# Quantised tiles stored to DRAM as rows, and transposed by the transfers that load the feed-forward operands

**Profiler page.** One profiled execution on the slowest core, in us unless ns is written; L12 is line 12 of the kernel. 1 busy time (PEld: TensorE's weight loads), 2 busy tenths in 40 slices (PEclk: granted clock), 3 DMA queues, 4 the chain that ended last, 5 costly groups with the idle time before them and its releaser, 6 DMA issues.

```text
span 2470.6 us, 40426 instructions; the slowest of 8 cores (2447.5 to 2470.6 us)
## 1 busy us (share of the span) xinstructions
PE 2254.0 (91%) x12264; PEld 922.1 (37%) x12264; DVE 2124.6 (86%) x2532; ACT 1522.3 (62%) x1842; POOL 4.2 (0%) x20
## 2 busy tenths in 40 slices
PE   3789999999999999989998968999999999999996
PEld 2333333333333333322322223444444444444443
DVE  6688999889889999989999238999999999999986
ACT  0446788899889999988998933333333333333332
POOL 0000000000000000000000000000000000000000
PEclk9889999999999999999999988999999999999998
DMA  7432223232232223243222315343333333333322
GB/s 174 126 75 72 73 72 91 74 88 68 78 91 78 73 76 84 76 134 118 79 77 74 99 39 154 87 98 80 98 90 86 90 84 92 84 83 92 83 75 75
DMA packets 215598, 218.69 MB, mean 89 GB/s; under 512 B 157792, under 2 KB 161888, under 8 KB 214240
## 3 DMA queue, kind: packets, MB, share of 16 engines
q1 hardware_dynamic: 214944, 216.06, 32.7%
q10 hardware_dynamic: 448, 0.03, 0.0%
HBM read 141.59 MB, written 45.88 MB: 76 GB/s over the span
## 4 chain that ended last, share of the span: by engine, by line
DVE 38%; PE 33%; issue 17%; DMA 7%; ACT 4%; DVEq 1%; SPq 1%; POOL 0%; ACTq 0%; POOLq 0%
PE ps_o L1532 7%; PE ps_o L1476 6%; PE ps_o L1534 5%; DVE hm L1189 4%; DVE hg L1214 4%; PE ps_a L1515 4%; DVE hu L1202 4%; DVE hg L1200 4%; PE ps_b L1515 3%; DMA rb<-rr_s 3%; ACT expb L1333 2%; DMA rr_s<-rr 2%; PE ps_o L1580 2%; DVE hm L1194 2%; DVE qt L1121 1%
## 5 line engine op out<-in xcount | busy, mean ns | idle before, releaser
L1333 ACT ACTIVATE expb<-ps_a,nbias 128x1024 bf16<-128x1024 f32 x576 | 617.4, 1072 | 97.5 <-PE ps_a L1515 37.0
L1333 ACT ACTIVATE expb<-ps_b,nbias 128x1024 bf16<-128x1024 f32 (+1 forms) x576 | 589.7, 1024 | 61.4 <-PE ps_b L1515 25.3
L1532 PE MATMUL ps_o<-expb,VhX 128*128 128x512 bf16 (+3 forms) x1152 | 430.9, 375 | 24.1 <-DVE U L1053 21.8
L1534 PE MATMUL ps_o<-expb,VhX 128*128 128x512 bf16 (+3 forms) x1152 | 421.2, 368 | 0.0
L1563 PE MATMUL ps_b<-wg_sb,xqF 128*128 128x512 bf16 (+1 forms) x768 | 283.6, 370 | 45.3 <-ACT hu L1374 45.3
L1580 PE MATMUL ps_o<-wd_sb,hqT 128*128 128x512 bf16 x1408 | 310.4, 380 | 13.3 <-DMA hqT<-hq 13.3
L1563 PE MATMUL ps_a<-wg_sb,xqF 128*128 128x512 bf16 (+1 forms) x768 | 278.7, 363 | 7.4 <-ACT hu L1374 7.3
L1566 PE MATMUL ps_b<-wu_sb,xqF 128*128 128x512 bf16 (+1 forms) x768 | 283.6, 370 | 0.0
L1566 PE MATMUL ps_a<-wu_sb,xqF 128*128 128x512 bf16 (+1 forms) x768 | 278.7, 363 | 0.0
L1515 PE MATMUL ps_a<-QT,KT 64*128 64x512 bf16 (+1 forms) x1152 | 220.7, 378 | 15.1 <-ACT expb L1333 9.6
L1515 PE MATMUL ps_b<-QT,KT 64*128 64x512 bf16 (+2 forms) x1152 | 213.6, 366 | 10.7 <-ACT expb L1333 6.0
(11 more groups left out here) (128 smaller groups left out, 3131.4 us busy)
## 6 DMA issues: line engine op xcount, KB each, us to landing
x_t<-L_attn_x SPq DMA_DIRECT2D x32, 512.0 KB, 4.9
rb<-rr_s SPq DMA_DIRECT2D x128, 128.0 KB, 4.0
xr<-L_attn_x SPq DMA_DIRECT2D x32, 512.0 KB, 4.4
out<-g_sb SPq DMA_DIRECT2D x32, 512.0 KB, 3.1
qv<-L_ffn_w_gate SPq DMA_DIRECT2D x22, 512.0 KB, 4.2
qv<-L_ffn_w_up SPq DMA_DIRECT2D x22, 512.0 KB, 4.7
qv<-L_ffn_w_down SPq DMA_DIRECT2D x16, 704.0 KB, 5.1
xv<-L_attn_x SPq DMA_DIRECT2D x20, 512.0 KB, 4.5
```

The source lines that it names most:

```text
L1333: ac.activation(expb[:, e % NB, :, j0:512], simp[:, :, j0:512], AF.Exp, bias=nbias[:, s % 2, w:w + 1]).then_inc(ex_ac, 1)
L1532: pe.matmul(ao0[:, j0:512], VhX[:, k, 0:128], expb[:, e % NB, 0, j0:512], start=(k == 0), stop=(k == kvmax - 1), skip_group_check=True)
L1534: pe.matmul(ao1[:, j0:512], VhX[:, k, 64:192], expb[:, e % NB, 1, j0:512], start=(k == 0), stop=(k == kvmax - 1), skip_group_check=True).t ...
```

**Old kernel.**

| | before |
|---|---|
| median of 3 runs | 2473.65 us (2471.23 to 2475.07) |
| its runs | 2475.07, 2473.65 and 2471.23 us |
| span of the profiled execution (slowest core) | 2470.6 us; cores 2447.5 to 2470.6 us |
| PE busy | 2254.0 us, 91% |
| DVE busy | 2124.6 us, 86% |
| ACT busy | 1522.3 us, 62% |
| DMA queue of SyncE | 214944 packets, 216.06 MB, 32.7% of the 16 engines' span |

**Computes.**

```python
xn = layernorm(x)
# attention: s
xl = layernorm(xn) * ln_g + ln_b
q = xl @ w_q.T; k, v = split(xl @ w_kv.T)          # 16 heads of q, one of k and v
s = layernorm(softmax(causal(q k^T)) v @ w_out.T) * lno_g + lno_b
# feed-forward: g
def fp4_quant_dequant(x):                           # blocks of 16 along the last dim
    scale = max(|xb|) / 6
    return grid[searchsorted(mid, |xb / scale|)] * sign(xb) * scale
gate = Q(xn) @ Q(w_gate).T; up = Q(xn) @ Q(w_up).T  # w_gate, w_up: [2816, 1024]
h = silu(gate) * up
g = silu(Q(h) @ Q(w_down).T)                        # w_down: [1024, 2816]
out = x + s * g
```

**Modification.** The quantised tile is stored as it is, rows on partitions, straight from qo. The loads of the feed-forward operands are transposing transfers: one per 128 rows of w_gate and w_up (22 each, 128x1024), one per 128 rows of w_down (8, 128x2816), one per tile of x. The transposes on TensorE, the copies from PSUM and the tile stg as a staging buffer are gone (its space stays allocated under the name spare, so that the layout is the same). The last operation of a call on a buffer of qo now waits for the store of two calls ago instead of for its transposes. The plan is made anew without these jobs. The parts of the diff that change only the plan's bookkeeping are cut.

```diff
@@ -372,20 +362,16 @@
             c = calls[qc]
             if qi == 0 and at("dq", qc) > t:
                 return None
-            if qi == NQOPS - 1 and (job_at("pe", "QT", qc - 2, 0) > t if qc >= 2 else
+            if qi == NQOPS - 1 and (at("sto", qc - 2) > t if qc >= 2 else
                                     job_at("pe", "WO", 16) > t):
-                return None
-            if qi == NQOPS - 1 and qc >= 2 and calls[qc - 2][0] == "d" and \
-                    job_at("pe", "QT", qc - 2, 1) > t:
                 return None
             ve.append(("q", qc, qi))
             d = qcost(c, qi)
             qi += 1
             if qi == NQOPS:
                 done[("q", qc)] = t + d + .1
-                qts.append(("QT", qc, 0))
-                if c[0] == "d":
-                    qts.append(("QT", qc, 1))
+                spev.append((t + d, ("qs", qc)))
+                done[("sto", qc)] = t + d + 4.
                 if qc + 2 < len(calls):
                     spev.append((t + d, ("q", qc + 2)))
                     done[("dq", qc + 2)] = t + d + 5.
@@ -449,10 +434,10 @@
     wd_d = din("L0_ffn_w_down", [C, J])
     out_d = nc.dram_tensor("out", [T, C], F32, kind="ExternalOutput").ap()
 
-    wqgT_s = dint("wqgT_s", [128, NJT, NCC, 128], BF16)
-    wquT_s = dint("wquT_s", [128, NJT, NCC, 128], BF16)
-    wqdT_s = dint("wqdT_s", [128, NCC, NJT, 128], BF16)
-    xqT_s = dint("xqT_s", [T // 128, 128, NCC, 128], BF16)
+    wqg_s = dint("wqg_s", [J, C], BF16)
+    wqu_s = dint("wqu_s", [J, C], BF16)
+    wqd_s = dint("wqd_s", [C, J], BF16)
+    xq_s = dint("xq_s", [T, C], BF16)
     s_s = dint("s_s", [T, C], BF16)
     kvb_s = dint("kvb_s", [128, 1], F32)
     rr_s = dint("rr_s", [2, 2, 512], F32)
@@ -727,18 +706,14 @@
                     sp.dma_start(out=dst[:, :1024],
                                  in_=base[sl(kind[1]), :]).then_inc(d_q[c % 2], 16)
 
-            def store_q(n):
-                c, g = jobs[n][1], jobs[n][2]
-                kind, m = calls[c], qjobs[n]
-                c0, nch = call_chunks(kind, g)
+            def store_q(c):
+                kind = calls[c]
+                dst = {"g": wqg_s, "u": wqu_s, "x": xq_s, "d": wqd_s}[kind[0]][sl(kind[1]), :]
                 if kind[0] == "d":
-                    dst = wqdT_s[:, kind[1], 11 * kind[2] + c0:11 * kind[2] + c0 + nch, :]
-                elif kind[0] == "x":
-                    dst = xqT_s[kind[1]]
-                else:
-                    dst = {"g": wqgT_s, "u": wquT_s}[kind[0]][:, kind[1], :, :]
-                sp.wait_ge(bg_ve, n + 1)
-                sp.dma_start(out=dst, in_=stg[:, m % 2, 0:nch, :]).then_inc(o_q[m % 2], 16)
+                    dst = wqd_s[sl(kind[1]), sl(kind[2], JH)]
+                sp.wait_ge(q_ve, c + 1)
+                sp.dma_start(out=dst, in_=qo[:, c % 2, 0:call_len(kind)]
+                             ).then_inc(o_q[c % 2], 16)
 
             def store_s(gt):
                 sp.wait_ge(st_ve, gt + 1)
@@ -754,19 +729,17 @@
                 j0, nj = units[i]
                 if i == 0:
                     sp.wait_ge(bg_ve, job_of[("G3", NS - 1)] + 1)
-                    n = 2 + 2 * NJT
-                    if name == "wu":
-                        n = len(qjobs)
-                        sp.wait_ge(bg_ve, job_of_qs[n - 1] + 1)
+                    n = 2 + 2 * NJT if name == "wg" else len(calls)
                     for b in range(2):
                         sp.wait_ge(o_q[b], 16 * ((n + 1 - b) // 2))
                     if name == "wg":
                         for t in range(2):
-                            sp.dma_start(out=xqF[:, t, :, :],
-                                         in_=xqT_s[t]).then_inc(d_xqF[t], 16)
-                dst, src = (wg_sb, wqgT_s) if name == "wg" else (wu_sb, wquT_s)
-                sp.dma_start(out=dst[:, j0:j0 + nj, :, :],
-                             in_=src[:, j0:j0 + nj, :, :]).then_inc(d_wgu[i], 16)
+                            sp.dma_start_transpose(out=xqF[:, t, :, :],
+                                                   in_=xq_s[sl(t), :]).then_inc(d_xqF[t], 16)
+                dst, src = (wg_sb, wqg_s) if name == "wg" else (wu_sb, wqu_s)
+                for jt in range(j0, j0 + nj):
+                    sp.dma_start_transpose(out=dst[:, jt, :, :],
+                                           in_=src[sl(jt), :]).then_inc(d_wgu[i], 16)
 
             def spread_sums(n):
 
@@ -851,7 +824,8 @@
                                            in_=xqo[:]).then_inc(d_xT[t % 2], 16)
                 else:
                     sp.wait_ge(gu_pe, 6 * (t - 1))
-                    sp.dma_start(out=xqF[:, t % 2, :, :], in_=xqT_s[t]).then_inc(d_xT[t % 2], 16)
+                    sp.dma_start_transpose(out=xqF[:, t % 2, :, :],
+                                           in_=xq_s[sl(t), :]).then_inc(d_xT[t % 2], 16)
 
             def store_out(t):
                 sp.wait_ge(fin_ve, t + 1)
@@ -865,7 +839,9 @@
             sp.wait_ge(bg_ve, len(jobs))
             sp.wait_ge(aon_ve, 8 * NS)
             sp.wait_ge(st_ve, NT)
-            sp.dma_start(out=wd_sb[:], in_=wqdT_s[:, :, :, :]).then_inc(d_wd, 16)
+            for i in range(NCC):
+                sp.dma_start_transpose(out=wd_sb[:, i, :, :],
+                                       in_=wqd_s[sl(i), :]).then_inc(d_wd, 16)
             for i in range(2):
                 sp.wait_ge(o_s[i], 16 * NT // 2)
             load_xs(0)
@@ -1006,13 +982,6 @@
                     if gt >= 2 and hf == 0:
                         ve.wait_ge(st_ve, gt - 1)
                     ve.tensor_copy(ot[:, gt % 2, sl(hf, 512)], bank).then_inc(bg_ve, 1)
-                elif kind == "QT":
-                    c, g = job[1], job[2]
-                    m = qjobs[n]
-                    nch = call_chunks(calls[c], g)[1]
-                    if m >= 2:
-                        ve.wait_ge(o_q[m % 2], 16 * (m // 2))
-                    ve.tensor_copy(stg[:, m % 2, 0:nch, :], tr[:, 0:nch, :]).then_inc(bg_ve, 1)
 
             def out_stats(gt):
 
@@ -1128,9 +1097,7 @@
 
                         ve.wait_ge(bg_pe, job_of[("WO", 16)] + 1)
                     else:
-
-                        g = 1 if calls[c - 2][0] == "d" else 0
-                        ve.wait_ge(bg_pe, job_of[("QT", c - 2, g)] + 1)
+                        ve.wait_ge(o_q[c % 2], 16 * (c // 2))
                     ve.tensor_tensor(blk(o), blk(cc),
                                      dqs.unsqueeze(2).broadcast_to([128, nb, 16]),
                                      ALU.mult).then_inc(q_ve, 1)
@@ -1450,25 +1417,19 @@
                 bank = bgp[:, n % 2, :]
                 trb = bank.bitcast(BF16)
                 bg_waits(n, p)
-                if kind in ("NT", "WQ", "WO", "QT"):
+                if kind in ("NT", "WQ", "WO"):
                     i = job[1]
-                    c0, nch = 0, 8
                     if kind == "NT":
                         src = xnl_t[:, i % 2, :]
                         pe.wait_ge(ap_ve, i + 1)
                     elif kind == "WQ":
                         src = cslot(i)
                         pe.wait_ge(wc_ve, i + 1)
-                    elif kind == "WO":
+                    else:
                         src = cslot(i)
                         pe.wait_ge(wo_ac, i - 8)
-                    else:
-                        src = qo[:, i % 2, :]
-                        c0, nch = call_chunks(calls[i], job[2])
-                        pe.wait_ge(q_ve, i + 1)
-                    lo, hi = (0, 4) if p == 0 else (4, nch)
-                    for ch in range(lo, hi):
-                        r = pe.transpose(trb[:, sl(ch)], src[:, sl(c0 + ch)], identb[:])
+                    for ch in range(4 * p, 4 * p + 4):
+                        r = pe.transpose(trb[:, sl(ch)], src[:, sl(ch)], identb[:])
                     if p == 1:
                         r.then_inc(bg_pe, 1)
                 elif kind in ("K", "QP", "OP"):
@@ -1554,7 +1515,7 @@
                     pe.wait_ge(d_xT[t % 2], 16 * (t // 2))
                 if t == 0:
 
-                    pe.wait_ge(d_wgu[i], 32)
+                    pe.wait_ge(d_wgu[i], 32 * nj)
                     pe.wait_ge(ex_ac, NE)
                 if n >= 2:
                     pe.wait_ge(sg_ac, n - 1)
@@ -1570,7 +1531,7 @@
 
             def down(t):
                 if t == 0:
-                    pe.wait_ge(d_wd, 16)
+                    pe.wait_ge(d_wd, 16 * NCC)
                     pe.wait_ge(aon_ve, 8 * NS)
                 else:
                     pe.wait_ge(gate_ac, t)
```

More of the change, by code:

```diff
@@ L52 @@
 PIECES = {"NT": 2, "WQ": 2, "WO": 2, "K": 4, "QP": 4, "V": 2, "G1": 3, "G2": 1, "G3": 1,
-          "OP": 4, "QT": 2}
+          "OP": 4}
 PECOST = {"NT": .27, "WQ": .27, "WO": .27, "K": .43, "QP": .43, "V": .6, "G1": .6,
-          "G2": .15, "G3": .15, "OP": .43, "QT": .27}
+          "G2": .15, "G3": .15, "OP": .43}
 EVCOST = {"NT": .8, "WQ": .8, "WO": .8, "K": 1.3, "QP": 1.3, "V": .5, "G1": .9, "G2": .6,
```

(29 more changed lines are left out.)

**After the run.** Change in run time: +1.1%.

The kernel became slower. In the first comparison it took 2504.91 us as the median of 4 runs (2491.36 to 2635.17) against 2474.36 us before; because the granted clock of one die was lower in some runs, all ratios here leave the slow ones out: 1.0111, 95% interval 1.0085 to 1.0138, some 27 us. A later comparison, on a chip where the kernel before took 2465.55 us, gave 1.0107 (1.0089 to 1.0126). The profiled execution took 2491.36 us, with a span of 2489.8 us.

What follows compares the result with a forecast made beforehand. TensorE was taken to pace from 185 to 500 us and ScalarE most steps later. From 2474 us, 27 us gained (16 and 11) and 4 us added for the down weights gave 2451 us, range 2430 to 2474.

Steps and rivals of the forecast that it cites:

- TensorE paces from 185 to 500 us, so its quarter of the transposes returns whole, 16 us: Early attention, 185 to 500 us: TensorE, busy 306 of 315 us, paces; its quarter of removed transposes returns about 16 us.
- Later a quarter of the remaining 45 us comes back, 11 us: Attention after 500 us: ScalarE's exponentials pace most steps, so of the remaining 45 us of transposes 11 us return.
- VectorE at 90% is not the limit, its 55 us become idle time: Quantisation beside attention: the 88 removed evictions, 55 us of VectorE, mostly become idle time, since VectorE does not limit.
- The gate and up loads run under attention: Gate and up weights: their transposing transfers run under attention; no time charged.
- The down weights are 16 issues of 1.39 us and cost 4 us: Feed-forward start: eight 128x2816 transposes, 16 issues of 1.39 us, take 22 us; up to some 25 us hide, 4 us charged.
- The way to a slower kernel that was named: Attention returns only 5 us; down weights take 112 us, holding h transposes some 60 us extra: about 2530 us; slower 0.10.
- the slack: Feed-forward start: up to some 25 us hide between the first h transpose, 1502.2 us, and first down projection, 1527.3 us.

**Why the prediction was wrong.**

The main cause of the measured 27 us is in two parts, and a third that should have outweighed them is missing. In a series of runs on one chip, loads that transpose, in place of plain ones of the same rows, cost 0.5% or 14 us: with each engine's list kept as before, only the transposes and evictions taken out, the kernel took 1.0045 of the time before with transposing loads and 0.9994 with plain ones. The order that the plan made without the transposes cost another 0.3% or 10 us: with plain loads it took 1.0028, against 0.9994 in the order of before. And the removed work was worth nothing that can be measured: that same 0.9994 (0.9975 to 1.0013) is the time of the kernel with the order of before and plain loads, though TensorE had lost 61 us of work and VectorE 55 us. The two prices add up to 0.9% of the 1.1%; the rest lies within the intervals. Held against the change itself, which was not run in that series, the loads come to 0.8% and the order to 0.7%.

- "TensorE paces from 185 to 500 us, so its quarter of the transposes returns whole, 16 us": the step that failed first. A busy share of 97% was read as pacing. VectorE copies the attention output of each of the 64 pairs out of PSUM, and copy 31 shows how far attention is: it came at 514.0 us before, 514.1 us after, and 515.5 and 514.5 us with the old order (transposing and plain loads). What TensorE no longer did there, it waited: over attention its waits for these copies grew from 15 us to 29 us with the old order and plain loads, though the copies were hardly later after the matmuls that they need (51 against 49 us of delay in sum). In 22 of 37 pairs before, transposes had stood exactly where TensorE waits for the copy. The quarter was wrong too: only 120 of the 624 transposes, 12 us, lay before 512 us.
- "Later a quarter of the remaining 45 us comes back, 11 us": it did not. Only in the last eight pairs, with the old order kept, was there a gain: 264 us instead of 270 us. The opposite test points the same way: 25 us of matmuls put into the change cost nothing in its waits and about 5 us elsewhere, a difference that the scatter of the runs nearly covers. At that rate, an estimate, all 61 us would be worth some 12 us; taking them out, with the order kept and plain loads, gave 6 us at most by the interval.
- "VectorE at 90% is not the limit, its 55 us become idle time": the first half is what misled. VectorE's list is where the longest waits of TensorE are made: TensorE waits for the copy of each pair, which stands in that list behind quantisation and behind a normalisation that waits for a transfer. The freed time did not become harmless idleness. With the old order, VectorE's waits for the reciprocals' way through DRAM grew from 20 to 40 us; with the new order the plan filled it with quantisation, which ended 45 us earlier to no one's use, while the copies came later (delays of 75 instead of 49 us in sum) and attention took 15 us longer.
- The remade order was not in the forecast at all, a term put at nothing. The forecast took away durations from a list, and the change replaced the list. The plan's own model of the engines sees the new order 15 us ahead; the chip had it 15 us behind.
- "The gate and up loads run under attention", at no charge: mis-sized. Four transposing issues in a row held the one queue for up to 8.8 us, the reciprocals of pair 51 (their sums inverted, on their way to DRAM) left 9 us late, and the stage of the gate loads took 4.5 us longer in the change and none longer with plain loads (251.5 against 251.0 us). Core by core, the transposing loads cost that stage about 5 us in either order: 254.9 against 250.3 us in the new one, 255.6 against 250.8 us in the old one.
- "The down weights are 16 issues of 1.39 us and cost 4 us": the mechanism was right, queue time ahead of the h transposes, but an issue of 2816 columns took 4.0 us, not 2.8 us, 32.9 us in all instead of 22; the first down matmul came 7.7 us later after the first gate matmul instead of 4.
- The way to a slower kernel that was named, ScalarE pacing so that the work returns only 5 us, and slow transposes from DRAM, had the size of the first part nearly right (nothing) but not its reason: ScalarE too is busy less after the change (263 instead of 273 of 300 us from 800 us on) and waits for TensorE. Its second part was in the right direction and far too large: 8 us beyond the slack, not 60 us.

The Trainium skill, on its page "Advanced Engine Details and Errata", section "X-Bar Transpose (TRN2)", says that "TRN2 transpose DMAs are as fast as regular DMAs". This case does not agree for loads from DRAM: the down weights had landed 22.5 us after their issue as one plain transfer and 24.7 us after the first issue as eight plain ones, but 35.1 us after it as eight transposes, the last of which was issued 28.9 us after the first.

What stays open: which of the many moves in the new order makes the copies late was not isolated, and what paces the stretch from 185 to 500 us, if not TensorE, is read from the waits and was not tested by speeding it up. By the ratios plain loads gain the changed kernel 20 us, by the traces 4 us: the plain loads were run in another series, where the kernel before took 8 us longer and where the change was not run, so that difference is not settled.

**What to carry to other kernels.**

Where several engines follow fixed lists and wait for each other, a busy share of 97% does not say that an engine paces; look for who idles, and for what, at the places where one list waits for another, and price removed work by a run that removes it alone, with the order kept. When a planner makes the order, taking work from its input makes two changes, less work and a new order, and the new order has to be judged on the chip. The transposing loads were dearer on their issuing queue than plain ones of the same rows (33 against 6 us for the down weights), so small transfers with a latency that matters should not stand behind a row of them.

**What the runs showed of the hardware.**

- A transposing load from DRAM held the queue of SyncE for 1.3 to 1.4 us (medians) at 128x1024, at most 5.1 us, and for 3.4 to 5.2 us at 128x2816. Plain issues of the same 128x2816 took 0.3 to 1.6 us.
- The granted clock mostly fell to the lower of its two levels (1.2 against 2.4 GHz) around the copies that TensorE waits for: 81 of 104 falls during attention came within 3 us after the start of a copy. In the case shown TensorE had waited 2.31 us, and its matmuls of 512 columns then took 0.63 instead of 0.38 us. The Trainium skill, "TensorE: Matmul & The Clock Gate", Part 1, names these two rates for a busy and an idle array; the clock records here agree, with full and half clock as their only levels.
- Work taken out of TensorE did not end its waits earlier: with 61 us of transposes gone and the order kept, its waits for copies grew from 15 us to 29 to 32 us, and the kernel was no faster.
- Raising the clock again did not shorten the kernel by itself: 20 us less of the lower clock went with an attention of the same length (1288 and 1287 us), since the work that raised it took the place of waits that stayed.
